# A scan stage with ScalarE's Silu and Softplus functions instead of chains of Exp and Ln

## The chip, the cores and the metric

The kernel runs on all 8 cores of one Trainium2 chip. The time is the device time of the slowest core, in microseconds (us). Each core works on its own images, all with one program.

## What is computed

The input has shape (32, 32, 56, 56). Four layers follow one another, each added to its input and each behind a group normalisation: a convolution of rank 4, a Mamba layer, a depthwise 5x5 convolution, and a scan of 1-d convolutions over rows and columns. The change lies in the second, whose core is

```python
def _mamba(x, W_in, conv_w, conv_b, W_x, W_dt, b_dt, A_log, D_skip, W_out):
    xz = x @ W_in.T
    xi, z = (xz[..., :d_inner], xz[..., d_inner:])
    xc = ...  # causal depthwise convolution of 4 taps over xi
    u = jax.nn.silu((xc + conv_b[:, None]).transpose(0, 2, 1))
    x_dbl = u @ W_x.T
    dt = jax.nn.softplus(x_dbl[..., :dt_rank] @ W_dt.T + b_dt)
    Bs, Cs = ...  # 16 states each
    A = -jnp.exp(A_log)

    def step(h, inp):
        dt_t, B_t, C_t, u_t = inp
        dA = jnp.exp(dt_t[..., None] * A)
        h = dA * h + (dt_t * u_t)[..., None] * B_t[:, None, :]
        return (h, jnp.einsum('bdn,bn->bd', h, C_t))
    ...
    y = ys.transpose(1, 0, 2) + u * D_skip
    return y * jax.nn.silu(z) @ W_out.T
```

It runs on two orderings of the channels (two branches), over 3136 positions.

## The kernel before

The Mamba layer is cut into 28 chunks (`J`): 7 pieces of 448 positions for each of 4 images. Chunk j is piece c = j // 4 of image q = j % 4. A chunk has 8 units u, each the states of one branch for 4 of the 16 state numbers, as 128 rows by two groups of 448. `gu` counts units through all chunks.

For each unit, ScalarE makes the decay factors exp(dt A) in two passes (`decay`, L1061) into one of two PSUM slots (`pairs[gu % 2]`), so the decays of unit gu may start only when scan gu-2 is done, and copies the carried state into the slot's first column (`put_in`, L1045). The input dt u B is made by `times_b`, on VectorE for units 0, 2, 3, 5, 6 (L1171) and on GpSimd for units 1, 4, 7 (L1256), into a ring of `DB_SLOTS` slots. VectorE runs the scan (L1185), GpSimd multiplies the states by C (`times_c`, L716), TensorE sums them over the state numbers (`add_states`, L878), VectorE gates with silu(z) (`gate`, L1158), TensorE projects out (L849) and ScalarE copies (`out_copy`, L1023).

B reaches `times_b` through TensorE: `spread_b` (L864) spreads one unit's rows over 128 partitions into the one bank `BK`. The next spread may start only when the bank is read, by VectorE itself or, for GpSimd's units, by ScalarE's `copy_b` (L1033). `SPREAD_ORDER` is the order of units in that bank. dt and dt u go through DRAM (`store_dd`, L755, then `spread`, L768, in four DMAs of 448 KB), C likewise (L736, L748); SP issues all of them in a fixed order.

The small inputs of a chunk are prepared ahead, in the gaps of the unit loops: TensorE makes xi and z (`uz`, L802 to L807), for chunk j+3 at unit 6 of chunk j. silu(v) is v / (1 + exp(-v)), computed as Exp (L940) on ScalarE, min and +1 (`silu_denominators`, L1150) on VectorE, Ln (L947), Exp with scale -1 (L954) on ScalarE, and the product (`silu`, L1139) on VectorE, all twice (u and z). TensorE projects dt (`dt_proj`, L814) and B and C (`bc_proj`, L823 and L825). softplus(x) is relu(x) + log(1 + exp(-|x|)) with the rounding of 1 + e made up for: Relu, Abs, Exp, two Identity passes and Ln (L962 to L988) on ScalarE, three adds (L1220, L1227, L1236) on GpSimd, which then makes dt u (`dtu`, L1243). All of ScalarE's functions are in one table set, loaded once at the start (L290). B is cut into three bf16 parts by `b_upper`, `b_middle`, `b_lower` (L1003 to L1015) with `minus_upper`, `minus_middle` (L832 to L839) on TensorE in between.

`Between` puts other work into the same loops: with q = 0 a normalisation of the layer's next input piece, with q = 1 (c >= 1) the projection and normalisation of a finished piece, with q = 2 and 3 (c >= 1) a quarter of a piece's depthwise matmuls (L1493), 30 of them in `D_SLOTS` slices at units 2 to 5, with ScalarE's copy (L1519) at unit 5.

Each engine runs its instructions strictly in the order of its program, and the order is written out by hand.

## Time and profile before

| what | value |
|---|---|
| median of 2 runs | 1123.39 us (1122.53 to 1124.26) |
| the profiled execution, its time | 1122.18 us |
| its span on the slowest core | 1120.4 us (the cores 1112.3 to 1120.4) |
| VectorE (DVE) busy | 799.9 us, 71% |
| ScalarE (ACT) busy | 773.2 us, 69% |
| GpSimd (POOL) busy | 699.7 us, 62% |
| TensorE (PE) busy | 869.0 us, 78% |
| first scan, last scan start | 155.8 us, 859.4 us |

The shares are means over stages with different limits. Before 156 us lies the first convolution, from 864 us on the rest of the depthwise layer and the row and column scans, in which VectorE and GpSimd are mostly idle; the scan stage in between is where the change works. PE's busy time is modelled, and its matmuls are pipelined. The number behind "x" is a count, and "<-" in a bracket names what ended the idle time ahead of an instruction.

### The profile page before, as it was taken

How to read it: one execution, taken by the hardware profiler on the slowest of the kernel's cores; microseconds unless marked ns; L12 is line 12 of the kernel's file. 1: busy time of each engine (PE TensorE's matmuls, PEld its weight loads, DVE VectorE, ACT ScalarE, POOL GpSimd, SP SyncE). 2: the span in 40 equal slices, each digit the busy share in tenths (PEclk: the TensorE clock that was granted, in tenths of full speed). 3: DMA queues.
4: the chain of work that ended last, by engine and by line, in shares of the span. 5: the costliest groups of instructions: out<-in, count | busy, mean ns of one | idle time of the engine just before them, and what ended most of it. 6: DMA issues, size and time to landing. Idle time of an engine off the chain costs nothing. (4 is left out here: it accounts for less than half of the span.)

```text
span 1120.4 us, 19358 instructions; the slowest of 8 cores (1112.3 to 1120.4 us)
## 1 busy us (share of the span) xinstructions
PE 869.0 (78%) x6733; PEld 356.9 (32%) x6733; DVE 799.9 (71%) x914; ACT 773.2 (69%) x1766; POOL 699.7 (62%) x494
## 2 busy tenths in 40 slices
PE   0998757767678778777866877677678889999995
PEld 0443211211122112212211222122122357767773
DVE  4253159899988999999899999999997732222222
ACT  1246668788877887787788778878853187654275
POOL 5100149899988999999999899999986200000001
PEclk9999757678867788888888888788878889999998
DMA  7800188878877787778778678877780100000001
GB/s 173 165 1 1 35 193 178 178 173 191 185 158 161 177 192 171 173 167 189 173 168 189 159 168 192 182 159 162 182 181 1 25 2 2 3 2 3 3 3 58
DMA packets 45364, 136.60 MB, mean 122 GB/s; under 512 B 12792, under 2 KB 18802, under 8 KB 45010
## 3 DMA queue, kind: packets, MB, share of 16 engines
q1 hardware_dynamic: 45266, 135.36, 53.7%
q8 instruction: 53, 0.87, 0.3%
q14 instruction: 45, 0.37, 0.1%
HBM read 107.81 MB, written 16.11 MB: 111 GB/s over the span
## 5 line engine op out<-in xcount | busy, mean ns | idle before, releaser
L1185 DVE TENSOR_TENSOR_SCAN a_arena<-k_pair,a_arena 128x898 f32<-128x898 f32 x224 | 448.6, 2016 | 18.4 <-ACT k_pair L1061 11.3
L716 POOL TENSOR_TENSOR a_arena<-a_arena 128x896 f32<-128x896 f32 x223 | 392.6, 1775 | 24.7 <-PE k_bank L878 17.1
L1061 ACT ACTIVATE k_pair<-a_arena,a_a_neg 128x448 f32<-128x448 f32 x448 | 265.1, 624 | 11.3 <-DVE a_arena L1185 10.1
L864 PE MATMUL k_bank<-a_B,a_sel 96*128 96x448 bf16 x224 | 101.2, 452 | 133.0 <-ACT a_BS L1033 89.5
L1171 DVE TENSOR_TENSOR a_arena<-k_bank,a_arena 128x896 f32<-128x896 f32 x140 | 150.5, 1075 | 20.8 <-PE k_bank L864 14.5
L1256 POOL TENSOR_TENSOR a_arena<-a_BS,a_arena 128x896 f32<-128x896 f32 x84 | 149.2, 1776 | 3.2 <-PE k_bank L878 2.3
L878 PE MATMUL k_bank<-a_arena,k_ksel 128*32 128x448 f32 x896 | 132.2, 672 | 23.6 <-POOL a_arena L716 22.0
L1812 POOL TENSOR_TENSOR d_OUT<-d_OUT,d_X3BC 128x896 f32<-128x896 f32 x3 | 6.3, 2084 | 220.8 <-ACT d_OUT L1946 220.8
L864 PEld LDWEIGHTS k_bank<-a_B,a_sel 96*128 96x128 bf16 x224 | 22.7, 101 | 289.0 <-ACT a_BS L1033 156.6
L1819 PE MATMUL k_bank<-d_warm 128*128 128x448 bf16 (+1 forms) x266 | 91.7, 374 | 0.0
L247 PE MATMUL k_bank<-a_arena 96*128 96x448 f32 x168 | 68.7, 565 | 28.5 <-DMA a_arena<-a_arena 27.8
L1493 PE MATMUL k_bank<-k_X,k_w_d 64*64 64x208 f32 (+7 forms) x414 | 90.0, 399 | 0.0
L312 ACT ACTIVATE k_X<-a_XH 32x112 f32<-32x112 f32 x112 | 45.2, 404 | 56.0 <-DVE a_XH L357 53.4
L2020 DVE TENSOR_TENSOR d_ROWS_T<-k_pair,d_ROWS_T 128x56 f32<-128x56 f32 x109 | 23.6, 216 | 77.2 <-PE k_pair L1870 77.2
L2020 DVE TENSOR_TENSOR d_COLS_T<-k_pair,d_COLS_T 128x56 f32<-128x56 f32 x109 | 23.6, 216 | 76.8 <-PE k_pair L1870 76.8
L1831 PE MATMUL k_pair<-d_BIASED,d_eye 128*64 128x56 f32 x872 | 63.4, 224 | 1.4 <-ACT d_BIASED L1919 1.4
L1033 ACT ACTIVATE a_BS<-k_bank 128x448 f32<-128x448 f32 x84 | 44.8, 533 | 26.9 <-PE k_bank L864 26.9
L1870 PE MATMUL k_pair<-d_COLS_T,d_wr 128*64 128x52 f32 (+1 forms) x1308 | 60.9, 228 | 0.0
L1870 PE MATMUL k_pair<-d_ROWS_T,d_wr 128*64 128x52 f32 (+1 forms) x1308 | 60.9, 228 | 0.0
L1493 PEld LDWEIGHTS k_bank<-k_X,k_w_d 64*64 64x64 f32 (+1 forms) x414 | 39.4, 161 | 54.8 <-issue 54.1
L814 PE MATMUL k_bank<-a_arena,a_w_dtp 128*128 128x448 f32 x56 | 50.0, 995 | 6.7 <-DVE a_arena L1139 6.7
L352 DVE TENSOR_TENSOR a_arena<-k_bank,a_arena 128x448 f32<-128x448 f32 x28 | 17.3, 624 | 52.5 <-PE k_bank L247 52.5
(196 smaller groups left out, 1465.3 us busy)
## 6 DMA issues: line engine op xcount, KB each, us to landing
a_arena<-c_scratch SPq DMA_DIRECT2D x224, 224.0 KB, 5.4
a_arena<-dd_scratch SPq DMA_DIRECT2D x108, 448.0 KB, 7.7
dd_scratch<-a_arena SPq DMA_DIRECT2D x28, 448.0 KB, 2.5
a_arena<-a_XH SPq DMA_DIRECT2D x112, 56.0 KB, 6.3
a_arena<-a_arena SPq DMA_DIRECT2D x12, 232.0 KB, 11.9
a_arena<-a_arena SPq DMA_DIRECT2D x12, 174.0 KB, 15.5
a_arena<-dd_scratch SPq DMA_DIRECT2D x8, 224.0 KB, 5.7
a_arena<-cw_scratch SPq DMA_DIRECT2D x4, 392.0 KB, 6.7
```

The lines of the kernel that those rows point to most:

```text
L247: ins = nc.tensor.matmul(CV[u % 3][:, 0:CHW], wconv[:, kw, :], stv[:, i, c * ROWS:(c + 1) * ROWS, kw:kw + W], start=(kw == 0), stop=(kw == 2))
L716: eng.tensor_tensor(HC[:, gu % 4, :, :], CS[:, g % C_SLOTS, gu % HALF_UNITS, :].unsqueeze(1).to_broadcast([P, DG, T]), HS[:, gu % UNITS_M, ...
L864: nc.tensor.matmul(BK[:, 0:T], sel[:, u, :], B3[:, k % 2, :], start=True, stop=True).then_inc(s_bsp, 1)
L878: ins = nc.tensor.matmul(Y[C * q:C * (q + 1), 0:T], ssum[:, :], HC[:, gu % 4, q % DG, :], start=False, stop=(pair % NG == NG - 1))
L1061: ins = nc.scalar.activation(decays(gu, dg), DDB[:, k % 2, br * DG + dg, 0, :], ACT.Exp, scale=a_neg[:, a:a + 1])
L1171: nc.vector.tensor_tensor(DB[:, gu % DB_SLOTS, :, 1:], BK[:, 0:T].unsqueeze(1).to_broadcast([P, DG, T]), DDB[:, k % 2, br * DG:(br + 1) * ...
L1185: nc.vector.tensor_tensor_scan(h, pairs[gu % 2][:, DA_AT:DA_AT + DG * T1], b, 0.0, ALU.mult, ALU.add).then_inc(s_scan, 1)
L1256: nc.gpsimd.tensor_tensor(DB[:, gu % DB_SLOTS, :, 1:], row.unsqueeze(1).to_broadcast([P, DG, T]), DDB[:, k % 2, br * DG:(br + 1) * DG, 1, ...
L1493: ins = nc.tensor.matmul(to[:, :, w0 * B:w1 * B], w_d[src, t, dst], rhs[:, :, (w0 + band) * B:(w1 + band) * B], start=(n == 0), stop=(n == ...
L1819: nc.tensor.matmul(IDLE[:, 0:width], warm[:, 0:P], warm[:, 0:width], start=True, stop=True)
L1831: nc.tensor.matmul(CV[n % 2][m0:m0 + HALF_M, 0:STEP], eye[:, m0:m0 + HALF_M], BIASED[:, p % 2, at:at + STEP], start=True, stop=False)
L1870: ins = nc.tensor.matmul(CV[n % 2][m0:m0 + HALF_M, lo * B:hi * B], w, buf[:, at + (lo + band) * B:at + (hi + band) * B], start=False, stop ...
```

## The change

silu becomes one pass of ScalarE's function Silu, softplus one pass of Softplus. These lie in table sets of their own, so `silus(j+2)` at unit 0 loads one set, makes both passes and `exp_set` loads the old set again; `softplus(j+2)` at unit 3 does the same. VectorE's `silu` and `silu_denominators` and three of GpSimd's four adds are gone. DD, where dt and dt u are kept for the store, gets two buffers, and the wait for the store is one chunk later. `put_in` serves two units at once; `DB_SLOTS` goes from 5 to 6.

The orders change: the B rows are spread in the order 1, 0, 2, 3, 4, 5, 7, 6, ScalarE's copies of them move (unit 4 at u = 2, unit 7 at u = 3, the next chunk's unit 1 at u = 5 instead of u = 7), `bc_proj` moves from u = 2 to u = 0, `minus_upper` from 4 to 2, `dtu` from 7 to 3, and the work of `Between` on TensorE starts at u = 3 instead of 2, with the depthwise matmuls in three slices instead of four. Its work on ScalarE and VectorE stays where it was.

```diff
+EXP_SET, SILU_SET, SOFTPLUS_SET = "natural_log_exp_and_others", "silu_and_others", "softplus"
...
-DB_SLOTS = 5
+DB_SLOTS = 6
...
-POOL_AT = {2: (0, POOL_UNITS[1]), 4: (0, POOL_UNITS[2]), 7: (1, POOL_UNITS[0])}
-SPREAD_AT = {0: ((0, 4), (0, 2)), 2: ((0, 7),), 6: ((1, 0),), 7: ((1, 1),)}
-SPREAD_ORDER = (0, 1, 4, 2, 3, 7, 5, 6)
+POOL_AT = {2: (0, POOL_UNITS[1]), 5: (0, POOL_UNITS[2]), 7: (1, POOL_UNITS[0])}
+SPREAD_ORDER = (1, 0, 2, 3, 4, 5, 7, 6)
...
-    DD = arena.cut(2, T)
+    DD = arena.cut(2, 2, T)
-    TEMPS = M.sb("TEMPS", [P, 6, T])
...
-            sp.dma_start(dd_dram[k % 2], DD[:, :, :]).then_inc(s_dst, 16)
+            sp.dma_start(dd_dram[k % 2], DD[:, k % 2, :, :]).then_inc(s_dst, 16)
...
-            ge(pe, s_ab, k)
+            ge(pe, s_dt, k)
...
-            if u == 0:
+            first = u == SPREAD_ORDER[0]
+            if first:
...
+        spread_b(1)
         dt_proj(1)
+        spread_b(0)
         uz(2)
-        spread_b(0)
-        spread_b(1)
         for j in range(J):
+            at = j * UNITS_M
             for u in range(UNITS_M):
-                for n, unit in SPREAD_AT.get(u, ()):
-                    spread_b((j + n) * UNITS_M + unit)
                 if u == 0:
+                    spread_b(at + 2)
                     dt_proj(j + 2)
-                if u == UZ_AT:
+                    bc_proj(j + 1)
+                if u == 1:
+                    if j > 0:
+                        add_states(j * NG - 1)
+                    spread_b(at + 3)
+                if u == 2:
+                    minus_upper(j + 1)
+                    spread_b(at + 4)
+                    out_proj(j - 1)
+                    spread_b(at + 5)
+                if u == 3:
+                    between.tensor(pe, j, u)
+                    spread_b(at + 7)
+                    skip_d(j)
+                if u == 4:
+                    spread_b(at + 6)
+                    add_states(j * NG)
+                    between.tensor(pe, j, u)
+                if u == 5:
+                    minus_middle(j + 1)
+                    add_states(j * NG + 1)
+                    between.tensor(pe, j, u)
+                    spread_b(at + UNITS_M + 1)
+                if u == 6:
+                    spread_b(at + UNITS_M)
                     between.tensor_done(pe, j)
                     uz(j + 3)
-                if u == 1:
-                    spread_b(j * UNITS_M + 3)
-                    if j > 0:
-                        add_states(j * NG - 1)
-                if u == 2:
-                    bc_proj(j + 1)
-                    spread_b(j * UNITS_M + 5)
-                    out_proj(j - 1)
-                if u == 3:
-                    skip_d(j)
-                    spread_b(j * UNITS_M + 6)
-                if u == 4:
-                    minus_upper(j + 1)
-                    add_states(j * NG)
-                if u == 5:
-                    add_states(j * NG + 1)
                 if u == 7:
                     add_states(j * NG + 2)
-                if u == 5:
-                    minus_middle(j + 1)
-                between.tensor(pe, j, u)
                 if j == J - 1 and u > UZ_AT - 1:
 
                     keep_warm(WARM_UNIT, UZ[1])
@@ -930,62 +915,29 @@
         keep_warm(WARM_GATE, UZ[1])
 
     def scalar(act):
...
-        def silu_exp(k):
+        def silus(k):
 
             if k >= J:
                 return
-            for n in range(2):
-                act.wait_ge(s_uz, 2 * k + n + 1)
-                ge(act, s_silu, 2 * (k - 1) + n + 1)
-                nc.scalar.activation(SE[:, n, :], UZ[n][:, 0:T], ACT.Exp, scale=-1.0, bias=minus_bias[:, n:n + 1]).then_inc(s_se, 1)
-
...
+            ge(act, s_sum, NG * (k - U_SLOTS) + 1)
+            ge(act, s_yg, k - Z_SLOTS + 1)
+            act.wait_ge(s_uz, 2 * k + 1)
+            nc.scalar.preload_act_table_set(SILU_SET)
+            nc.scalar.activation(U[:, k % U_SLOTS, :], UZ[0][:, 0:T], ACT.Silu, bias=conv_bias[:, 0:1]).then_inc(s_silu, 1)
+            act.wait_ge(s_uz, 2 * k + 2)
+            nc.scalar.activation(SZ[:, k % Z_SLOTS, :], UZ[1][:, 0:T], ACT.Silu, bias=vcol[:, 1:2]).then_inc(s_silu, 1)
+
+        def softplus(k):
             if k >= J:
-            act.wait_ge(s_q, k + 1)
-            nc.scalar.activation(SE[:, n, :], SE[:, n, :], ACT.Ln).then_inc(s_sl, 1)
...
-        def dt_raw(k):
-            if k >= J:
-                return
             act.wait_ge(s_dtp, k + 1)
-            ge(act, s_dt, k)
-            nc.scalar.activation(XR[:, :], DTP[:, 0:T], ACT.Relu, bias=b_dt[:, 0:1]).then_inc(s_xr, 1)
-            ge(act, s_lc, k)
-            nc.scalar.activation(EE, DTP[:, 0:T], ACT.Abs, bias=b_dt[:, 0:1]).then_inc(s_ab, 1)
...
+            ge(act, s_dst, 16 * (k - 1))
+            nc.scalar.preload_act_table_set(SOFTPLUS_SET)
+            nc.scalar.activation(DD[:, k % 2, 0, :], DTP[:, 0:T], ACT.Softplus, bias=b_dt[:, 0:1]).then_inc(s_dt, 1)
+
+        def exp_set(k):
+            if k < J:
+                nc.scalar.preload_act_table_set(EXP_SET)
...
-            ge(act, s_scan, gu - DB_SLOTS + 1)
+            ge(act, s_scan, gu - DB_SLOTS + 2)
-            nc.scalar.activation(DB[:, gu % DB_SLOTS, :, 0], CARRY[:, k % B, u, :], ACT.Copy).then_inc(s_in, 1)
+            slot = gu % DB_SLOTS
+            nc.scalar.activation(DB[:, slot:slot + 2, :, 0], CARRY[:, k % B, u:u + 2, :], ACT.Copy).then_inc(s_in, 1)
...
+        silus(0)
+        softplus(0)
         b_upper(0)
         c_copy(0)
...
+        silus(1)
+        copy_b(1)
+        softplus(1)
+        exp_set(0)
         put_in(0)
         decay(0)
-        copy_b(1)
         for j in range(J):
+            at = j * UNITS_M
             for u in range(UNITS_M):
-                gu = j * UNITS_M + u
                 if u == 0:
-                    silu_log(j + 2, 0)
-                    silu_log(j + 2, 1)
-                    silu_sigmoid(j + 2, 0)
-                    copy_b(gu + 4)
-                put_in(gu + 1)
-                decay(gu + 1)
-                if u == 0:
-                    silu_sigmoid(j + 2, 1)
+                    silus(j + 2)
+                    exp_set(j + 2)
+                if u == 3:
+                    softplus(j + 2)
+                    exp_set(j + 2)
+                if u % 2 == 1:
+                    put_in(at + u + 1)
+                decay(at + u + 1)
                 if u == 1:
-                    dt_raw(j + 2)
-                if u == 2:
-                    copy_b(gu + 5)
-                    sp_exp(j + 2)
                     c_copy(j + 1)
                     b_upper(j + 1)
+                if u == 2:
+                    copy_b(at + 4)
                 if u == 3:
                     out_copy(j - 1)
-                    sp_rounded(j + 2)
+                    copy_b(at + 7)
                 if u == 4:
                     b_middle(j + 1)
                 if u == 5:
                     b_lower(j + 1)
+                    copy_b(at + UNITS_M + 1)
                 between.scalar(act, j, u)
-                if u == 4:
-                    sp_negated(j + 2)
-                if u == 6:
-                    silu_exp(j + 3)
-                    sp_log(j + 2)
-                if u == 7:
-                    copy_b(gu + 2)
         out_copy(J - 1)
 
...
-            ge(v, s_sum, NG * (k - U_SLOTS) + 1)
-            ge(v, s_yg, k - Z_SLOTS + 1)
-            v.wait_ge(s_sg, 2 * k + n + 1)
-            to, bias = ((U[:, k % U_SLOTS, :], conv_bias[:, 0:1]), (SZ[:, k % Z_SLOTS, :], vcol[:, 1:2]))[n]
-            nc.vector.scalar_tensor_tensor(to, UZ[n][:, 0:T], bias, SE[:, n, :], ALU.add, ALU.mult).then_inc(s_silu, 1)
...
-            nc.vector.scalar_tensor_tensor(flat, flat, EXP_MAX, ones.to_broadcast([P, 2 * T]), ALU.min, ALU.add).then_inc(s_q, 1)
...
-            v.wait_ge(s_in, gu + 1)
+            v.wait_ge(s_in, gu // 2 + 1)
...
-                if u < 2:
-                    silu(j + 2, u)
-                if u == 7:
-                    silu_denominators(j + 3)
...
-        def sp_rest(k):
-            if k >= J:
-                return
-            pool.wait_ge(s_nv, k + 1)
-            nc.gpsimd.tensor_tensor(ER, VV, EE, ALU.add).then_inc(s_er, 1)
...
-            nc.gpsimd.tensor_tensor(DD[:, 0, :], XR[:, :], LL, ALU.add).then_inc(s_dt, 1)
...
         def dtu(k):
             if k >= J:
                 return
             pool.wait_ge(s_dt, k + 1)
             pool.wait_ge(s_silu, 2 * k + 1)
-            nc.gpsimd.tensor_tensor(DD[:, 1, :], DD[:, 0, :], U[:, k % U_SLOTS, :], ALU.mult).then_inc(s_dtu, 1)
+            ge(pool, s_dst, 16 * (k - 1))
+            nc.gpsimd.tensor_tensor(DD[:, k % 2, 1, :], DD[:, k % 2, 0, :], U[:, k % U_SLOTS, :], ALU.mult).then_inc(s_dtu, 1)
...
-                if u == 5:
-                    sp_rest(j + 2)
-                if u == 7:
-                    log_full(j + 2)
-                    dt_sum(j + 2)
+                if u == 3:
                     dtu(j + 2)
                 if u in POOL_AT:
                     ahead, unit = POOL_AT[u]
...
-D_SLOTS = 4
+D_SLOTS = 3
...
-            if u == 2:
-
-                pe.wait_ge(s_ab, min(j + 3, CHUNKS))
+            if u == 3:
+
+                pe.wait_ge(s_dt, min(j + 3, CHUNKS))
             if q == 0 and c + 1 < NCH:
-                if u == 2:
+                if u == 3:
                     n_center(c + 1)
-                if u == 3:
+                if u == 4:
                     n_variance(pe, c + 1)
-                if u == 4:
+                if u == 5:
                     n_again(pe, c + 1)
             if q == 1 and c >= 1:
...
-            if q >= 2 and c >= 1 and 2 <= u < 2 + D_SLOTS:
-                depthwise.tensor_rows(pe, D_ROWS[2 * (c - 1) + q - 2], u - 2, D_SLOTS)
+            if q >= 2 and c >= 1 and 3 <= u < 3 + D_SLOTS:
+                depthwise.tensor_rows(pe, D_ROWS[2 * (c - 1) + q - 2], u - 3, D_SLOTS)
```

## Rows read from the trace of the kernel before

**Rows 1.** Windows: one chunk each, of depthwise, normalisation and projection kind.

```profile
core 5: us, PE busy (x) PEld busy (x) DVE busy (x) ACT busy (x) POOL busy (x), PEclk, DMA share, GB/s
...
519.10:545.15 26.05, 20.81 (x105) 6.51 (x105) 23.63 (x18) 20.08 (x45) 22.60 (x18) 0.83 0.71 160
...
571.19:595.22 24.03, 17.77 (x81) 4.72 (x81) 23.74 (x20) 21.28 (x47) 23.87 (x18) 0.86 0.84 187
595.22:620.76 25.54, 17.81 (x81) 4.75 (x81) 25.40 (x25) 21.46 (x48) 25.13 (x18) 0.83 0.83 187
```

**Rows 2.** Timeline, DVE, depthwise chunk: start, duration in us, then line [idle before].

```profile
545.68 3.94 DVE L1185 TENSOR_TENSOR_SCAN a_arena<-k_pair,a_arena 128x898 f32<-128x898 f32 x2
...
555.99 2.03 DVE L1185 TENSOR_TENSOR_SCAN a_arena<-k_pair,a_arena 128x898 f32<-128x898 f32 x1 [0.54 <-ACT k_pair L1061]
559.14 1.09 DVE L1171 TENSOR_TENSOR a_arena<-k_bank,a_arena 128x896 f32<-128x896 f32 x1 [1.13 <-PE k_bank L864]
```

**Rows 3.** Timeline, PE, the same depthwise chunk.

```profile
550.50 1.02 PE L869 MATMUL k_bank<-a_arena,a_diag_d 128*128 128x448 f32 x2
551.36 0.35 PE L864 MATMUL k_bank<-a_B,a_sel 96*128 96x448 bf16 x1
551.65 1.64 PE L1493 MATMUL k_bank<-k_X,k_w_d 64*64 64x208 f32 x8
...
553.50 0.96 PE L878 MATMUL k_bank<-a_arena,k_ksel 128*32 128x448 f32 x8
```

**Rows 4.** Groups by line, DVE, 200 to 860 us: busy us, mean ns, idle before.

```profile
L1150 DVE SCALAR_TENSOR_TENSOR a_TEMPS<-a_TEMPS,k_bank 128x896 f32<-128x896 f32 x24 | 25.5, 1063 | 0.6 <-ACT a_TEMPS L940 0.6
L1139 DVE SCALAR_TENSOR_TENSOR a_arena<-k_bank,a_conv_bias,a_TEMPS 128x448 f32<-128x448 f32 x24 | 16.0, 667 | 0.0
L1158 DVE TENSOR_TENSOR a_TEMPS<-k_bank,a_arena 128x448 f32<-128x448 f32 x26 | 16.0, 614 | 0.5 <-PE k_bank L878 0.5
L1139 DVE SCALAR_TENSOR_TENSOR a_arena<-k_bank,a_vcol,a_TEMPS 128x448 f32<-128x448 f32 x24 | 15.8, 660 | 0.0
```

**Rows 5.** Timeline, POOL, lead-in: the last add and the first `dtu`.

```profile
137.44 1.13 POOL L1236 TENSOR_TENSOR a_arena<-a_TEMPS 128x448 f32<-128x448 f32 x1
138.65 1.13 POOL L1243 TENSOR_TENSOR a_arena<-a_arena 128x448 f32<-128x448 f32 x1
```

**Rows 6.** Groups by line, ACT, 200 to 860 us.

```profile
L1045 ACT ACTIVATE a_arena<-a_CARRY 128x2 f32<-128x2 f32 x208 | 40.9, 196 | 0.6
L940 ACT ACTIVATE a_TEMPS<-k_bank,a_minus_bias 128x448 f32<-128x448 f32 x48 | 30.3, 633 | 6.8 <-PE k_bank L802 3.3 <-PE k_bank L807 0.6
L954 ACT ACTIVATE a_TEMPS<-a_TEMPS 128x448 f32<-128x448 f32 x48 | 27.1, 565 | 0.0
...
L962 ACT ACTIVATE a_TEMPS<-k_bank,a_b_dt 128x448 f32<-128x448 f32 x24 | 14.9, 620 | 0.0
L988 ACT ACTIVATE a_TEMPS<-a_TEMPS 128x448 f32<-128x448 f32 x25 | 14.2, 567 | 0.0
```

**Rows 7.** Timeline, ACT, the start of the kernel: its only table load.

```profile
3.73 1.28 ACT L290 ACT_TABLE_LOAD   x1 [3.73 <-POOL a_XH L216]
5.02 0.39 ACT L292 ACTIVATE a_arena<-a_arena 56x224 f32<-56x224 f32 x1
```

**Rows 8.** Timeline, ACT, lead-in: first silu pass, last preparation ahead of decay 0, decay 0.

```profile
124.90 0.64 ACT L940 ACTIVATE a_TEMPS<-k_bank,a_minus_bias 128x448 f32<-128x448 f32 x1 [1.61 <-PE k_bank L805]
...
152.50 1.14 ACT L940 ACTIVATE a_TEMPS<-k_bank,a_minus_bias 128x448 f32<-128x448 f32 x2
...
153.62 1.19 ACT L1061 ACTIVATE k_pair<-a_arena,a_a_neg 128x448 f32<-128x448 f32 x2
```

**Rows 9.** Timeline, SP's queue, lead-in: the first dt store and spreads.

```profile
139.81 0.35 SPq L755 DMA_DIRECT2D dd_scratch<-a_arena  x1
142.32 3.59 SPq L768 DMA_DIRECT2D a_arena<-dd_scratch  x8
```

**Rows 10.** Timeline, DVE: the first scan.

```profile
155.85 2.03 DVE L1185 TENSOR_TENSOR_SCAN a_arena<-k_pair,a_arena 128x898 f32<-128x898 f32 x1
```

129 lines of the change are left out of this document (13 added, 116 removed).

## The prediction

> **What bounds the kernel now.** I read the cores' spans first (all eight within 1112 to 1120 us, so one core speaks for all), then the busy share by slice: VectorE and GpSimd are full from about 156 to 864 us, the scan stage, and the change touches only that stage. A table of windows of one chunk each comes next [rows 1]. It shows three kinds of chunk: with matmuls of the depthwise part (two of four, period 26.0 us), with a normalisation (24.0) and with a projection (25.5), mean 25.4. VectorE is busy 23.6 to 25.4 us of them: all of the second and third kind to within 0.3 us, but in a depthwise chunk 2.4 us are missing. ScalarE has 3 to 6 us free, GpSimd up to 3, TensorE 5. So VectorE sets the pace, helped in half of the chunks by waits. The timeline of VectorE in a depthwise chunk [rows 2] shows them: a scan waits for decay factors of ScalarE, a `times_b` for the B row that TensorE spreads. TensorE's timeline there [rows 3] is one unbroken run, in which two slices of depthwise matmuls lie ahead of what is waited for. The reader is to see that four engines in strict order are linked by short buffers: decays have two slots, the spread B row has one.
>
> **VectorE loses** per chunk one `silu_denominators` (1.063 us) and two `silu` (0.667 and 0.660) [rows 4]. Consecutive instructions overlap: two scans take 3.94 us where one takes 2.02 [rows 2], so 0.08 us less each. Removed: 1.063 + 0.667 + 0.660 - 0.24 = 2.15 us. Left: 21.5 us in a depthwise chunk, 21.6 with normalisation, 23.25 with projection.
>
> **GpSimd loses** three of four adds of 1.13 us [rows 5], leaving 22.6 to 25.2 minus 3.3 = 19.3 to 21.9. It gives cover, not time. `dtu` moves from unit 7 to unit 3 and its store with it; the store stands behind the second C spread in SP's order and ahead of the next chunk's spread, as before. Nothing is late for it.
>
> **ScalarE loses** six silu passes (two each of 0.633, about 0.57 and 0.565), Relu and Abs of 0.62, four passes of about 0.57, and four of eight `put_in` (0.196) [rows 6]: 3.5 + 1.24 + 2.3 + 0.8 = 7.8 us of durations, less about 0.08 of overlap for each of 16, 6.5 us. **It gains** three function passes and four table loads. The trace shows no Silu or Softplus. Below is Exp out of PSUM with a bias at 0.633 and Relu at 0.62 [rows 6]; even at twice that a chunk would gain 1.9 us. I take 0.62, since two different functions agree, so 1.8 us. The only table load of the trace takes 1.28 us and the next instruction starts 0.01 us behind it [rows 7]; nothing ran ahead of it, so what emptying the engine costs is not seen. Below nothing but this 1.28 is possible; above, it could be as long again, 2.57. I take 1.28 + 0.1 for the lost overlap, 5.5 us per chunk. Net +0.8: ScalarE has 20.9 us in a depthwise chunk, 22.1 in the others [rows 1]. It is then as full as VectorE, and in the normalisation chunk fuller.
>
> The Trainium skill (ScalarE: Activation LUTs, What ACT_TABLE_LOAD costs) adds 1.38 us of drain to the 1.28 and counts 2.66 us for every switch. By the row the sum is 5.5 us per chunk, by the page 10.6; the row shows no gap behind the load, and nothing of what lies ahead.
>
> **Where the stretches lie.** Time zero is the start of scan 0, VectorE without waits: scan 1.94, `times_b` 0.98 to 1.0, gate 0.54 [rows 2, 4]. Scan 6 of the chunk before ends at -2.9, and `decay(0)` may start only then, ending at -1.75. Behind it stands the silu stretch: load 1.28, two passes 1.2, load 1.28, 0.1, to 2.1. `decay(1)` ends at 3.25, scan 1 wants it at 2.9: 0.35 us late. Decays 2 and 3 and three copies fill ScalarE to 7.6; the softplus stretch (1.28 + 0.62 + 1.28 + 0.1) ends at 10.9, `decay(4)` with its `put_in` at 12.15 where scan 4 wants it at 11.25. So the front half of a chunk loses about 0.9 us.
>
> **TensorE's new order** comes next. The B row of unit 7 follows `times_b(5)`, which ends at 12.05. Behind it, before the rows of units 1 and 0 of the next chunk: spread 0.4, `skip_d` 0.9, spread 0.3, `add_states` 0.9, depthwise slice 2.0, 0.3, 0.9, slice 2.0, spread 0.35, ScalarE's copy 0.55, spread 0.4 [rows 3] (eight of its 30 matmuls take 1.64 - 0.09, so ten 1.95; the copy is taken as a ScalarE pass of 0.57, the 0.3 are `minus_middle`, taken as a spread). That is 9.3 us, so `times_b(0)` starts at 21.4, ends at 22.4, and scan 7 ends at 24.3. Without this VectorE would be there at 21.9. What the early spread buys (unit 1 copied at unit 5, not 7) is paid because it stands behind the third slice. Depthwise chunk: 24.2. With normalisation there are no slices, but Square, Ln and Exp (1.7 us) go between `decay(4)` and `decay(6)`, which comes at 18.3 where 17.0 + 0.6 is wanted: 21.6 + 0.9 + 0.7 = 23.2, say 23.4. With projection 23.25 + 0.9 = 24.15, say 24.3. Mean of four: (24.2 + 24.2 + 23.4 + 24.3) / 4 = 24.0, against 25.4: 1.4 us. 26 chunks have this work (the last two prepare nothing): 36 us.
>
> Spreads of dt and C are started as before. The DMA share times the period is 18.5 to 21.7 us [rows 1]; this hides under 24, and would show if the chunk fell under 22. DB's sixth slot and the paired `put_in` cost nothing: VectorE waits for their semaphore one copy earlier.
>
> **Lead-in.** From the first silu pass to the end of the first `dtu` are 124.90 to 139.8 [rows 5, 8], 14.9 us. Now load, pass, projection (ends at about 129), load, pass, `dtu`: about 132.2. This saves 7.6 us, but chunk 1's chain stands ahead of decay 0 too (its last pass is at 152.50 now, decay 0 at 153.62 [rows 8]), and its five scalar passes with waits in between shrink to load, two passes, copy, load, pass, load. I put decay 0 at 143 instead of 153.6 and the first scan at 144.5 instead of 155.85 [rows 10]: 11 us. The dt spread, issued 2.5 us behind its store [rows 9], is issued at 135 and lands by 142, just in time.
>
> **Sum**: the profiled execution took 1122.2 us (span 1120.4), 1.2 below the median of 1123.4. 1122 - 36 - 11 = 1075.
>
> **Rivals.** (A) Waits vanish as the old depthwise waits did in other chunks [rows 1]: VectorE's own (21.5 x 2 + 21.6 + 23.25) / 4 = 22.0 plus 0.4. 26 x 3.0 + 11 = 89, 1033 us. Against it are ScalarE's 22.1 and DMA's 21.7. Chance 0.15. (B) The new order eats the gain: one more late handover of a microsecond per chunk, say `copy_b(7)` or the uz projection, waiting behind a table load, makes it 25.0. 26 x 0.4 + 11 gives 1101, and up to 1125. For it: PE's runs and two-slot decays; against it: before, half the chunks had no wait at all. Chance 0.15. (C) Slower: the switch costs twice its row. ScalarE's chunk, 20.9 or 22.1 now, is then on mean 21.5 + 5.2 = 26.7, plus 0.9 of waits for VectorE and PE: 27.5, so 26 x 2.1 = 55 us more, and the lead-in with its five loads saves 5, not 11: 1172 us. It decides from the point where ScalarE's chunk passes 25.4, that is 1.38 + (25.4 - 0.9 - 21.5) / 4 = 2.1 us per switch. For it: the trace never shows a load behind running work. Against: no gap after it. Chance 0.16; this is the skill's rule above, whose 2.66 would give about 1183. (D) The functions do not come as one pass, or a matmul stretch at a lower clock stretches PE's 9.3 us to 12: within 2% or slower, 0.04.
>
> **Numbers.** My forecast (1050 to 1097) has 0.5. A measurement of this kernel can tell about 2%, so 1101 to 1146 is "same". Faster 0.69 (forecast and A, and a little of the ground between), same 0.14 (most of B), slower 0.17. The range leaves out C and the end of A: 1035 to 1120.
>
> **What would show it.** Table loads: 28 + 28 + 53 = 109 beside the first, at 1.28 us, with the next pass right behind (C falls) and the distance from the pass before. VectorE: no line for silu; idle before scans by ScalarE grown to some 20 us, before `times_b` by the spread of B to some 25. Windows of chunks near 24.2, 23.4, 24.3. First scan near 144.5. It is wrong if a gap stands around each load, if GpSimd or a DMA ends VectorE's waits, or if depthwise chunks are not the ones with most idle time.

## The result and the profile after

| | before | after |
|---|---|---|
| time, median (range), us | 1122.86 (1118.6 to 1129.11), 10 runs | 1131.74 (1128.56 to 1143.79), 11 runs |
| ratio, 95% interval | | 1.0077 (1.0059 to 1.0095) |
| span of the profiled core, us | 1120.4 | 1129.5 |
| first gate, last gate, us | 187.97, 863.68 | 180.87, 872.81 |

Executions in which the cores of one half of the chip show a lower granted clock and take longer count in medians and ranges, but not in the ratios. The gates (the line that multiplies a finished chunk by silu(z)) mark the chunks. Between the two profiled cores the first gate comes 7.1 us earlier and the last 9.1 later, so the 27 periods between, forecast 36 us shorter, are 16.2 us longer. The two cores do not start the stage at the same time, so the means over all eight cores are the better measure: first gate 10.4 us earlier, last gate 10.7 later, 21.1 us more in between. Behind the last gate both profiled cores take 256.7 us. The page of the changed kernel, its head and groups (columns as in [rows 4]):

```profile
PE 871.9 (77%) x6733; PEld 364.8 (32%) x6733; DVE 735.6 (65%) x827; ACT 787.6 (70%) x1511; POOL 701.2 (62%) x410
...
L695 POOL TENSOR_TENSOR a_arena<-a_arena 128x896 f32<-128x896 f32 x223 | 463.9, 2087 | 53.1 <-PE k_bank L858 32.3
...
L1078 DVE TENSOR_TENSOR a_arena<-k_bank,a_arena 128x896 f32<-128x896 f32 x140 | 150.4, 1075 | 82.4 <-issue 32.5
L1131 POOL TENSOR_TENSOR a_arena<-a_BS,a_arena 128x896 f32<-128x896 f32 x84 | 174.9, 2082 | 6.8 <-issue 5.2
...
L940 ACT ACT_TABLE_LOAD x53 | 68.0, 1283 | 0.9
```

Two things stand out. GpSimd's multiplications (L695 is `times_c`, L1131 its `times_b`) are the same instructions as before on the same shapes, and take 2087 and 2082 ns where before they took 1775. And VectorE sits idle 82 us ahead of its own `times_b` (L1078).

Windows of the changed kernel from gate to gate (columns as in [rows 1]), for a projection chunk, two depthwise chunks and a normalisation chunk:

```profile
596.80:623.95 27.15, 19.38 (x81) 5.10 (x81) 23.46 (x21) 22.27 (x39) 24.38 (x15) 0.79 0.85 185
623.95:650.24 26.29, 20.65 (x105) 7.10 (x105) 21.27 (x15) 20.71 (x37) 23.96 (x15) 0.82 0.78 171
650.24:677.04 26.80, 21.17 (x105) 7.09 (x105) 21.28 (x16) 20.78 (x37) 23.95 (x15) 0.82 0.72 166
677.04:702.42 25.38, 18.66 (x81) 5.11 (x81) 21.86 (x16) 21.96 (x39) 23.68 (x15) 0.80 0.56 132
```

VectorE's work is what was forecast (21.3 us in a depthwise, 21.9 in a normalisation and 23.5 in a projection chunk, against 21.5, 21.6 and 23.25), ScalarE's too (20.7 in a depthwise and 22.0 to 22.3 in the other chunks, against 20.9 and 22.1). The periods are not. Means over 20 such windows of each kernel, five of a kind, worked out from them:

| period (VectorE's idle share of it), us | normalisation | projection | depthwise, first | depthwise, second |
|---|---|---|---|---|
| before | 24.1 (0.3) | 25.5 (0.1) | 26.1 (2.5) | 26.2 (2.5) |
| forecast | 23.4 | 24.3 | 24.2 | 24.2 |
| after | 25.4 (3.5) | 26.4 (2.9) | 26.1 (4.8) | 26.4 (5.1) |

Where VectorE idles, in the timeline of VectorE over one depthwise chunk and the normalisation chunk behind it (start, duration, then the wait in brackets):

```profile
656.10 2.03 DVE L1092 TENSOR_TENSOR_SCAN a_arena<-k_pair,a_arena 128x898 f32<-128x898 f32 x1 [0.41 <-ACT k_pair L1014]
658.78 1.09 DVE L1078 TENSOR_TENSOR a_arena<-k_bank,a_arena 128x896 f32<-128x896 f32 x1 [0.65 <-PE k_bank L844]
...
667.08 1.09 DVE L1078 TENSOR_TENSOR a_arena<-k_bank,a_arena 128x896 f32<-128x896 f32 x1 [3.36 <-issue]
...
674.11 2.03 DVE L1092 TENSOR_TENSOR_SCAN a_arena<-k_pair,a_arena 128x898 f32<-128x898 f32 x1 [1.11 <-ACT k_pair L1014]
...
690.50 0.69 DVE L412 SCALAR_TENSOR_TENSOR a_XH<-k_bank,a_shift,k_norm_temps 128x448 f32<-128x448 f32 x1 [1.90 <-ACT k_norm_temps L326]
```

These are scan 4 and scan 1 waiting for `decay` (0.41 and 1.11), `times_b(6)` for its B row (0.65), the turn of the depthwise chunk (from here on, "the turn" is the stretch from `times_b(5)` to `times_b(0)` of the next chunk), where `times_b(0)` waits 3.36 us, and in the normalisation chunk 1.90 us for Exp. The profile names no releaser ("issue") for the 3.36 us; the B row that `times_b(0)` needs is spread at 666.62 in the rows below and ends at 666.98, just ahead of it. TensorE in the same depthwise chunk:

```profile
649.67 0.36 PE L811 MATMUL k_bank<-a_B,a_minus_eye 32*32 32x448 bf16 x1 [2.31 <-ACT a_B L955]
...
653.52 2.69 PE L1358 MATMUL k_bank<-k_X,k_w_d 128*128 128x224 f32 x10 [1.11 <-ACT a_arena L936]
656.15 0.55 PE L844 MATMUL k_bank<-a_B,a_sel 96*128 96x448 bf16 x1
656.51 1.86 PE L849 MATMUL k_bank<-a_arena,a_diag_d 128*128 128x448 f32 x2
...
658.67 1.66 PE L858 MATMUL k_bank<-a_arena,k_ksel 128*32 128x448 f32 x8
660.26 2.21 PE L1358 MATMUL k_bank<-k_X,k_w_d 128*128 128x224 f32 x10
...
662.69 0.96 PE L858 MATMUL k_bank<-a_arena,k_ksel 128*32 128x448 f32 x8
663.58 2.21 PE L1358 MATMUL k_bank<-k_X,k_w_d 64*64 64x208 f32 x10
665.63 0.35 PE L844 MATMUL k_bank<-a_B,a_sel 96*128 96x448 bf16 x1
666.62 0.36 PE L844 MATMUL k_bank<-a_B,a_sel 96*128 96x448 bf16 x1 [0.64 <-ACT a_BS L985]
```

The run is unbroken again, but its first part goes at half the clock: eight matmuls of `add_states` take 1.66 us at 658.67 and 0.96 at 662.69, `skip_d` 1.86 where it took 1.02 before [rows 3]. In windows with the columns of [rows 1] the granted clock, PEclk, is the third number from the end (1.00 is 2.4 GHz, 0.50 is 1.2); first the depthwise chunk of [rows 3], then the one above:

```profile
541.00:549.00 8.00, 6.75 (x38) 1.42 (x36) 7.75 (x7) 6.26 (x15) 8.00 (x7) 0.50 0.82 195
550.00:559.00 9.00, 8.89 (x51) 3.15 (x49) 7.47 (x5) 4.92 (x12) 8.28 (x7) 1.00 0.78 176
```

```profile
655.70:660.26 4.56, 4.56 (x17) 0.96 (x13) 3.51 (x3) 4.21 (x9) 3.28 (x4) 0.51 0.40 87
660.26:667.08 6.82, 6.18 (x36) 2.52 (x33) 3.46 (x3) 1.59 (x4) 6.54 (x4) 1.00 0.88 236
```

So the kernel before has its stretch at 1.2 GHz too, some 10 us in such a chunk, but it ends at 549.7, ahead of `skip_d` (550.50); in the changed kernel it lasts until 660.2, and `skip_d`, the spread of unit 6 and the first sums lie in it. The mean granted clock of the cores is about the same (0.844 to 0.856 before, 0.850 to 0.860 after); what changed is which matmuls the slow stretch covers. It is so in nearly all chunks, as the groups of `skip_d` from 200 to 860 us show (ns are those of one of its two matmuls; before, then after):

```profile
L869 PE MATMUL k_bank<-a_arena,a_diag_d 128*128 128x448 f32 x52 | 28.4, 629 | 16.0 <-ACT k_XM L1023 15.8
```

```profile
L849 PE MATMUL k_bank<-a_arena,a_diag_d 128*128 128x448 f32 x51 | 45.2, 988 | 1.3 <-ACT k_XM L975 1.0
```

ScalarE's loads in the same stretch:

```profile
651.54 1.28 ACT L935 ACT_TABLE_LOAD   x1
652.83 0.63 ACT L936 ACTIVATE a_arena<-k_bank,a_b_dt 128x448 f32<-128x448 f32 x1
653.48 1.28 ACT L940 ACT_TABLE_LOAD   x1
654.78 0.21 ACT L998 ACTIVATE a_arena<-a_CARRY 128x4 f32<-128x4 f32 x1
```

The second load starts 0.02 us behind a pass and the next instruction 0.02 behind the load: 1.28 us and no more, with work ahead of it too. Softplus takes 0.63, and so does Silu.

At the turn ScalarE is held up as well. It waits for the spread of the next chunk's unit 1 ahead of `copy_b`, and `decay(0)`, whose slot had been free since scan 6 ended at 663.7, starts at 667.91:

```profile
666.02 0.54 ACT L985 ACTIVATE a_BS<-k_bank 128x448 f32<-128x448 f32 x1 [2.69 <-PE k_bank L844]
...
667.91 1.19 ACT L1014 ACTIVATE k_pair<-a_arena,a_a_neg 128x448 f32<-128x448 f32 x2
```

Behind it stands the silu stretch, so the turn of one chunk is also why scan 1 of the next waits 1.11 us.

### The profile page after: what moved, and what is told of

Same layout as the page of the kernel before. It is cut to its first block and busy times, and to the rows that moved or that the text cites. A ratio compares the mean times of both kernels' runs of the same rounds, so it can differ in the third digit from the quotient of the medians.

```text
span 1129.5 us, 18685 instructions; the slowest of 8 cores (1125.3 to 1129.5 us)
## 1 busy us (share of the span) xinstructions
PE 871.9 (77%) x6733; PEld 364.8 (32%) x6733; DVE 735.6 (65%) x827; ACT 787.6 (70%) x1511; POOL 701.2 (62%) x410
## 5 line engine op out<-in xcount | busy, mean ns | idle before, releaser
L695 POOL TENSOR_TENSOR a_arena<-a_arena 128x896 f32<-128x896 f32 x223 | 463.9, 2087 | 53.1 <-PE k_bank L858 32.3
L1014 ACT ACTIVATE k_pair<-a_arena,a_a_neg 128x448 f32<-128x448 f32 x448 | 265.5, 625 | 19.3 <-DVE a_arena L1092 16.8
L1078 DVE TENSOR_TENSOR a_arena<-k_bank,a_arena 128x896 f32<-128x896 f32 x140 | 150.4, 1075 | 82.4 <-issue 32.5
L1131 POOL TENSOR_TENSOR a_arena<-a_BS,a_arena 128x896 f32<-128x896 f32 x84 | 174.9, 2082 | 6.8 <-issue 5.2
L858 PE MATMUL k_bank<-a_arena,k_ksel 128*32 128x448 f32 x896 | 127.5, 646 | 42.2 <-POOL a_arena L695 40.8
L1677 POOL TENSOR_TENSOR d_OUT<-d_OUT,d_X3BC 128x896 f32<-128x896 f32 x3 | 6.3, 2088 | 220.8 <-ACT d_OUT L1811 220.8
L1358 PE MATMUL k_bank<-k_X,k_w_d 64*64 64x208 f32 (+7 forms) x414 | 95.0, 435 | 10.6 <-ACT a_arena L936 10.6
L1885 DVE TENSOR_TENSOR d_ROWS_T<-k_pair,d_ROWS_T 128x56 f32<-128x56 f32 x109 | 23.6, 217 | 77.1 <-PE k_pair L1735 77.1
L1885 DVE TENSOR_TENSOR d_COLS_T<-k_pair,d_COLS_T 128x56 f32<-128x56 f32 x109 | 23.6, 217 | 76.8 <-PE k_pair L1735 76.8
L1358 PEld LDWEIGHTS k_bank<-k_X,k_w_d 64*64 64x64 f32 (+1 forms) x414 | 44.5, 180 | 70.7 <-issue 52.8
L858 PEld LDWEIGHTS k_bank<-a_arena,k_ksel 128*32 128x32 f32 x896 | 19.2, 117 | 117.0 <-POOL a_arena L695 70.7
```

Source lines behind the costliest of these rows:

```text
L695: eng.tensor_tensor(HC[:, gu % 4, :, :], CS[:, g % C_SLOTS, gu % HALF_UNITS, :].unsqueeze(1).to_broadcast([P, DG, T]), HS[:, gu % UNITS_M, ...
L858: ins = nc.tensor.matmul(Y[C * q:C * (q + 1), 0:T], ssum[:, :], HC[:, gu % 4, q % DG, :], start=False, stop=(pair % NG == NG - 1))
L1014: ins = nc.scalar.activation(decays(gu, dg), DDB[:, k % 2, br * DG + dg, 0, :], ACT.Exp, scale=a_neg[:, a:a + 1])
L1078: nc.vector.tensor_tensor(DB[:, gu % DB_SLOTS, :, 1:], BK[:, 0:T].unsqueeze(1).to_broadcast([P, DG, T]), DDB[:, k % 2, br * DG:(br + 1) * ...
L1131: nc.gpsimd.tensor_tensor(DB[:, gu % DB_SLOTS, :, 1:], row.unsqueeze(1).to_broadcast([P, DG, T]), DDB[:, k % 2, br * DG:(br + 1) * DG, 1, ...
L1358: ins = nc.tensor.matmul(to[:, :, w0 * B:w1 * B], w_d[src, t, dst], rhs[:, :, (w0 + band) * B:(w1 + band) * B], start=(n == 0), stop=(n == ...
```

## The experiments

Each is compared with the kernel before, run on the same chip beside it (medians 1121.5 to 1125.3). Where two changed kernels from different chips are compared, the difference of medians is given; the one by ratios lies up to 4 us away.

**GpSimd's slower multiplications: e1 to e4.** The new DD and DB tiles move all that is cut behind them in the arena. Reckoned modulo 16 bytes from the sizes of the tiles, the C rows and dt*u stood at 8 before, the B row at 0, and of the two rows of states one at 12 and one at 0; now C and dt*u stand at 0, the rest as before. The tiles were moved on by a few unused floats:

```diff
+    arena.at += 2                      # e1; 1 in e3, 3 in e4
     DDB = arena.cut(2, QUADS, 2 * T)
...
     CS = arena.cut(C_SLOTS, HALF_UNITS, T)
+    arena.at += 14                     # 16 in all
```

> The changed kernel with its dt and C copies (DDB and CS, two inputs of GpSimd's multiplications) 8 bytes higher in SBUF; nothing else moves. Theory A (start addresses): all 308 multiplications of GpSimd took 2.09 us in the changed kernel and 1.775 us before, and what they have in common is that DDB and CS went from 8 to 0 bytes past a multiple of 16; shifted back they take 1.78 us, GpSimd loses 11 x 0.31 = 3.4 us per chunk, and the kernel comes to 1085 to 1110 us. Theory B (company): GpSimd is slower because of what now runs beside it (other functions and table loads on ScalarE, a VectorE with gaps); then the shift does nothing: 2.09 us, about 1131 us. Theory C: addresses set the duration, but GpSimd is not what the changed kernel waits for (TensorE and ScalarE are): 1.78 us, and still 1120 to 1131 us.

> The kernel before with DDB and CS 8 bytes higher, so that they stand as in the changed kernel, on a multiple of 16. Theory A (start addresses): GpSimd's 308 multiplications take 2.09 instead of 1.775 us, its chunk grows from about 24.4 to 27.8 us and it becomes the bound: 1123 + 28 x 2.5 = about 1190 us. Theory B (company): nothing changes, 1.775 us and 1123 us.

Measured: e1 1127.57 us, ratio 1.0038 (1.0004 to 1.0071); e2, the kernel before with the same 8 bytes, 1179.91, ratio 1.0468 (1.0374 to 1.0562). The groups of POOL, first e1, then e2:

```profile
L697 POOL TENSOR_TENSOR a_arena<-a_arena 128x896 f32<-128x896 f32 x223 | 394.7, 1775 | 135.5 <-PE k_bank L860 65.4 <-DVE a_arena L1094 65.1 <-DMA a_arena<-c_scratch 2.5
```

```profile
L718 POOL TENSOR_TENSOR a_arena<-a_arena 128x896 f32<-128x896 f32 x223 | 462.5, 2092 | 1.4 <-DVE a_arena L1187 1.4
```

The address alone sets the duration, both ways. In the kernel before it costs 57 us: GpSimd idled 24.7 us in all ahead of these multiplications, and in e2 1.4. In the changed kernel, whose GpSimd had been relieved of three adds, it costs only 4 (1131.74 against 1127.57, the two intervals of the ratio overlapping): theory C of e1.

> The changed kernel with DDB and CS 4 bytes higher (4 past a multiple of 16). If what counts is that the start is no multiple of 16, 1.78 us; if only an 8-byte offset does it, 2.09 us; theory B gives 2.09 us.

> The changed kernel with DDB and CS 12 bytes higher (12 past a multiple of 16, where the states HS start too). If what counts is the distance between the two inputs, times_c (both at 12) differs from GpSimd's times_b (0 and 12); if only the position of DDB and CS counts, both have one duration, 1.78 or 2.09 us. Theory B gives 2.09 us for both.

One run each, 1130.56 us both. By 4 bytes `times_c` takes 1926 ns and `times_b` 1773; by 12, 1942 and 2088, so it is the distance of the inputs that counts, the first case of e4. In all cases seen the start of the second input less that of the first, mod 16 bytes, was 4 or 8 for a fast row of 448 and 0 or 12 for a slow one; `times_c` has two rows whose distance shifts by 4 bytes (449 floats a row), so it can be half fast. All later kernels have the 8 bytes unless said.

**The table loads: e5, e6.** Silu and Softplus replaced by Relu (the output is another), all four loads of the loop and the five of the lead-in gone; in e6 only Softplus and its loads.

```diff
-            nc.scalar.preload_act_table_set(SILU_SET)
-            nc.scalar.activation(U[...], UZ[0][:, 0:T], ACT.Silu, bias=...)
+            nc.scalar.activation(U[...], UZ[0][:, 0:T], ACT.Relu, bias=...)
```

> The shifted changed kernel (GpSimd at 1.775 us, 1127.6 us) without any table load in the scan stage: Silu and Softplus are replaced by Relu, a pass of the same shape that every set has, so silu and softplus are not computed; 104 loads in the chunk loops and 5 in the lead-in are gone, 5.1 us of ScalarE per chunk. Theory L (ScalarE's stretches set the pace): VectorE's waits for decays and for Ln and Exp go, chunks fall from 25.2 to 27.1 us to about 22 to 23, 1127.6 - 26 x 3.2 - 6 = about 1040 us. Theory P (TensorE's order sets it): only the 0.4 and 0.6 us in front of scans go, the 3.4 us ahead of times_b(0) in depthwise chunks stay, 1127.6 - 26 x 1 - 6 = about 1095 us.

> The same with only the softplus stretch without its two loads (Softplus replaced by Relu, so softplus is not computed; Silu and its loads stay). Theory L: 2.57 us off ScalarE's chain ahead of decay 4 and of everything on TensorE that waits for softplus; if this stretch is the costly one, most of what the run without any load gives, about 1065 us; if both cost alike, half, about 1085 us. Theory P: 1110 us or more.

e5: 1088.76 us, ratio 0.9673 (0.9624 to 0.9722), 39 less than e1. That lies between theory L (1040) and theory P (1095), nearer P. The first gate does not move (176.4 us on the mean of the cores, 176.7 in e1), so it is the 104 loads of the loop, 133 us of ScalarE's time, that cost 39, 1.5 us a chunk; periods fall to 23.6 (normalisation), 25.6 (projection), 23.8 and 23.6 (depthwise). Not all of it need be ScalarE's time: without the loads the granted clock is higher too (0.869 to 0.884 by core against 0.852 to 0.862), and a matmul of `skip_d` takes 715 to 794 ns by core, against 978 to 996. How much of the 39 us comes by that way is not known. Even free switches would not have brought 1075. e6: 1118.1 (1111.99 to 1124.21, two runs), and its profile shows why it doesn't settle: the same program, core by core, in two paces.

```profile
core 2: 1086.5 us, clock 0.886
...
core 5: 1122.3 us, clock 0.852
```

On core 2 `skip_d` takes 719 ns on average, on core 5 809; VectorE waits ahead of `times_b` 39 and 62 us. Pace and granted clock go together; which is the cause these rows can't say.

**TensorE's run at the turn: e7 to e11, e15, e17.**

```diff
                     spread_b(at + 7)
-                    skip_d(j)                        # e7
                 if u == 4:
                     spread_b(at + 6)
+                    skip_d(j)                        # e7
...
-                    between.tensor(pe, j, u)         # e8, depthwise chunks only
                     spread_b(at + UNITS_M + 1)
                 if u == 6:
                     spread_b(at + UNITS_M)
+                    between.tensor(pe, j, 5)         # e8; the copy of the rows goes to unit 6
```

> The shifted changed kernel with one move on TensorE: skip_d behind the spread of unit 6 instead of ahead of it. All chunks show 0.65 us of VectorE waiting for that spread before times_b(6), and the granted clock makes skip_d 1.86 us there. If TensorE's order is on the path (theory P), 0.65 us x 26 = 17 us go, about 1111 us; if the time comes back at the next wait (ScalarE's Ln, or the slices in front of unit 1's spread), which theory L and theory P's second half both say, 1120 us or more.

> The shifted changed kernel; in the depthwise chunks the two B rows of the next chunk (units 1 and 0) are spread ahead of the third slice of depthwise matmuls, not behind it, and ScalarE's copy of the slice's result goes behind decay 7. Theory P: the 3.4 us of waiting ahead of times_b(0) shrink by the slice's 2.2 us in 11 chunks and ScalarE's decay 7 comes earlier too: 11 x 2.2 to 11 x 3 = 24 to 33 us less, about 1100 us. Theory L: ScalarE is behind by its own work, the wait turns up at the next scan, 1120 us or more.

e7: 1157.49, ratio 1.0278 (1.0249 to 1.0306), 30 us worse by one move, where a gain of 17 us or little change was expected. The wait of 0.65 us at `times_b(6)` is gone, and the timeline of VectorE shows what came for it at the turn:

```profile
654.00 1.09 DVE L1080 TENSOR_TENSOR a_arena<-k_bank,a_arena 128x896 f32<-128x896 f32 x1 [5.49 <-issue]
```

In e7 the spread of unit 6 has nothing beside which ScalarE's copy of unit 7 could run, and TensorE waits 0.64 us for it; and the granted clock stays at 0.50 until 5.5 us ahead of the last spread, in the changed kernel's chunk above until 6.4, so the second slice takes 2.88 us instead of 2.21.

e8: 1115.81, ratio 0.9904 (0.9874 to 0.9934), 12 us better, where theory P gave 24 to 33.

In e9 `b_upper` goes ahead of `put_in` and `decay` at unit 1, to take away the 2.31 us that TensorE waits for it ahead of the half-clock stretch; e10 is e8 and e9 together, e11 the same without the 8 bytes.

> The shifted changed kernel (1127.6 us) with b_upper, a 0.54 us copy on ScalarE, ahead of decay 2 instead of behind it and behind c_copy. TensorE idles 2.4 us for it in each chunk (minus_upper), its longest idle, and its matmuls run at the lower clock from then on for about 9 us: skip_d takes 1.86 us instead of 1.0, a spread 0.56 instead of 0.36. Theory K (that idle brings the lower clock, and the lower clock makes TensorE's run between times_b(5) and the next chunk's rows 11.4 us where I had 9.3): the idle falls to about 1 us, most of that run stays at the upper level, skip_d near 1.0 us, and 1 to 2.1 us per chunk go, 1075 to 1100 us. Theory N (only the order counts; the next spread waits for times_b(3) of VectorE anyway, 0.6 us later): skip_d stays at 1.86, 1122 to 1130 us.

> The same move together with the two B rows ahead of the third slice (that alone gave 1115.8 us). Theory K: both gains, 1065 to 1090 us. Theory N: 1110 to 1117 us.

> As the one before, with DDB and CS where the changed kernel has them, so that GpSimd's multiplications take 2.09 us and its chunk 23.7 to 24.2 us of work. If GpSimd's slowness is hidden only because TensorE and ScalarE are later still, it shows here: with theory K, 15 to 35 us more than with the shift; with theory N, 3 to 5 us, as in the changed kernel.

e9: 1129.67, ratio 1.0073 (1.0053 to 1.0093). Groups of PE from 200 to 860 us, e1 and then e9:

```profile
L851 PE MATMUL k_bank<-a_arena,a_diag_d 128*128 128x448 f32 x52 | 46.4, 996 | 1.2 <-ACT k_XM L977 1.0
...
L813 PE MATMUL k_bank<-a_B,a_minus_eye 32*32 32x448 bf16 x25 | 10.1, 404 | 43.2 <-ACT a_B L957 43.1
```

```profile
L846 PE MATMUL k_bank<-a_B,a_sel 96*128 96x448 bf16 x203 | 92.7, 457 | 89.4 <-DVE a_arena L1081 64.9 <-ACT a_BS L987 15.9 <-ACT a_B L969 8.7
L851 PE MATMUL k_bank<-a_arena,a_diag_d 128*128 128x448 f32 x52 | 46.7, 1001 | 2.0 <-ACT k_XM L977 1.4
...
L813 PE MATMUL k_bank<-a_B,a_minus_eye 32*32 32x448 bf16 x24 | 9.7, 406 | 7.5 <-ACT a_B L957 7.5
```

The wait went from 43 to 7.5 us and came back one instruction on, ahead of the next spread, for VectorE (32.9 to 64.9); a matmul of `skip_d` stayed at 1001 ns. So e9 moved TensorE's idle time ahead of the run and hardly shortened it, and whether that idle time brings the low clock is not tested by it. What sets where the slow stretch lies stays open. e10: 1116.48, ratio 0.9955 (0.994 to 0.9969), no better than e8; e11: 1127.49, 1.0045 (1.002 to 1.007), so GpSimd's slowness costs 11 us there, more than the 3 to 5 of theory N and less than the 15 of theory K.

In e15 the third slice, in its old place, is cut from ten matmuls to two (the rows come out wrong; a first form of this edit, e14, gave no time); e17 puts two slices behind the spreads.

> The shifted kernel with the third slice of the depthwise rows in the 12 chunks that have one cut from ten matmuls to its last, in its old place ahead of the spread of the next unit 1: 2.0 us of TensorE work less in each (the rows come out wrong). Theory T (TensorE's run from times_b(5) to the spread of the next unit 0 ends the wait at the chunk's turn): 12 x 2.0 = 24 us less than 1127.6, 1104 +- 6, against 12 us by the mere move of that slice. Rival (the move gained for another reason, the later copy of the rows on ScalarE, and the slice itself costs nothing): 1122 to 1128.

> A candidate: the shifted kernel with the second and the third slice of the depthwise chunks both behind the spread of the next unit 0, the copy of the rows at unit 7, and the wait for it and the next input projection behind the last sums of the chunk. By theory T the run of TensorE at the turn is 4.4 us shorter in 12 chunks; the wait there is 2.8 to 3.9 us, so up to 40 us less than 1127.6, unless the next wait (the input projection, now behind both slices, for the Silu passes at the head of the next chunk) takes its place: then 1115 to 1130, and the wait shows on ScalarE ahead of the Silu passes. I take 1105 +- 12.

e15: 1098.01, ratio 0.9794 (0.9759 to 0.9828), 29.6 us less than e1 where 24 were expected from 12 chunks. Windows, two depthwise chunks and a normalisation chunk:

```profile
603.24:627.09 23.85, 18.13 (x97) 6.46 (x97) 21.27 (x16) 20.70 (x37) 20.55 (x15) 0.86 0.82 188
627.09:650.95 23.86, 18.12 (x97) 6.46 (x97) 21.27 (x16) 20.77 (x37) 20.59 (x15) 0.86 0.79 185
650.95:676.36 25.41, 18.73 (x81) 5.17 (x81) 21.86 (x16) 22.07 (x39) 20.58 (x15) 0.80 0.63 151
```

23.85 against some 26.3 in e1, and the other kinds hardly moved (25.4 and 26.0 on average, 25.2 and 26.5 in e1). The run at the turn sets the period of a depthwise chunk. How much of it was taken away is another matter. The slice lost 1.56 us, not 2.0, since two matmuls remain:

```profile
615.19 0.65 PE L1361 MATMUL k_bank<-k_X,k_w_d 128*128 128x224 f32 x2
```

From the end of `times_b(5)` to `times_b(0)` it is 8.4 us in this chunk (608.7 to 617.1), against 11.4 in e1. The other half of these 3.0 us is mostly clock: 2.4 GHz is granted from 610.4 on, some 1.7 us behind the end of `times_b(5)` where it was 4.5 in the changed kernel, so the sums behind `skip_d` take 0.96 us and not 1.66.

e17: 1114.36, ratio 0.993 (0.9908 to 0.9951), no better than e8: what is moved behind the spreads is not gone, and VectorE's waits for `decay` grew from 23.6 to 41.8 us.

**What VectorE's relief is worth: e12, e13, e16.** e12 is e5 and e8 together. e13 puts the three removed passes back on a scratch tile that nobody reads, at their old places; e16 puts them behind the work of units 5 and 6.

```diff
                 between.vector(v, j, u)
+                if u < 2: silu_again(u)              # e16: both at u == 5
+                if u == 7: denominators_again()      # e16: at u == 6
```

> The arena shifted by 8 bytes, no table load in the loop (Silu and Softplus replaced by Relu, which needs no table of its own; the output is another) and the third slice of the depthwise chunks behind the spreads of the next units 1 and 0. The question is how the two costs add: the table loads are worth 39 us alone (1127.6 to 1088.8), the move 12 us alone (1127.6 to 1115.8). Theory S (the two stand at different places of a chunk: the loads delay decays in the first half, the slices delay the spread at the chunk's turn): they add, 1077 +- 5, and the wait of times_b(0) of the next chunk ahead of it falls from 28.8 us (12 times) to under 12. Theory O (one delay covers the other; whichever is left sets the period): 1085 to 1089, no gain beyond the loads.

> The shifted kernel with the three VectorE passes that the change removed put back in their old places, on a scratch tile that nothing else reads: two 128x448 behind the scans of units 0 and 1 and one 128x896 behind unit 7, about 2.4 us a chunk and 60 us in all; no other engine waits for them. Theory V (the prediction's: VectorE's busy time sets the period, what it is relieved of is gained): 1127.6 plus 50 to 60, about 1182. Theory W (VectorE waits in the changed kernel about as long as it was relieved, since the period is set by the waits for the spread and for the decays): the added passes lie largely in its idle time, 1130 to 1145.

> The same three VectorE passes as in e13 (61 us dearer than the shifted kernel), with the two 128x448 behind the scan of unit 5 and the 128x896 behind that of unit 6, after times_b(5) and ahead of the wait for the spread of the next unit 0. Theory P (a chunk's period is VectorE's own stretch from times_b(0) to times_b(5) plus TensorE's run from there to the spread of the next unit 0, beside which VectorE waits 2.8 to 3.9 us in the depthwise chunks and about 2 in the others): the passes lie in the wait, hidden in 12 chunks and in part in the others, 1128 to 1150. Theory V (VectorE's busy time sets the period wherever the work stands): 1188 as in e13.

e12: 1077.66, ratio 0.9599 (0.9568 to 0.9629): 39 and 12 us add (1127.6 to 1077.7; by the ratios some 7 us are missing from the sum), so loads and turn cost for the most part at different places. e13: 1188.31, ratio 1.0585 (1.0556 to 1.0614), 61 us more than e1, as if VectorE had no slack, though it idles some 4 us a chunk. That is near what theory V, the prediction's own, gave (1182). e16: 1180.45, ratio 1.0532 (1.0477 to 1.0586), where at most 1150 was expected. By kind (means as above), for e1, e13 and e16:

| period (VectorE's busy time in it), us | normalisation | projection | depthwise, first | depthwise, second |
|---|---|---|---|---|
| e1 | 25.2 (21.9) | 26.5 (23.5) | 26.0 (21.3) | 26.5 (21.3) |
| e13 | 28.2 (24.6) | 30.2 (27.0) | 27.2 (23.4) | 27.0 (23.4) |
| e16 | 28.3 (24.8) | 29.2 (26.2) | 26.5 (25.4) | 26.9 (25.9) |

In depthwise chunks e16 hides 4 us and more of VectorE's work for 0.4 to 0.5 us of period: there the wait at the turn is free time. In the others both pay in full. In those chunks the wait stands ahead of the pass that needs Exp, and e16's passes stand behind that pass, so they lay in no wait; my expectation had missed that. e13 also shows a collision: passes of VectorE with both inputs in SBUF and multiplications of GpSimd stretch one another, VectorE first, then GpSimd:

```profile
590.92 1.07 DVE L1075 SCALAR_TENSOR_TENSOR a_SCR<-a_SCR 128x896 f32<-128x896 f32 x1
...
618.62 1.69 DVE L1075 SCALAR_TENSOR_TENSOR a_SCR<-a_SCR 128x896 f32<-128x896 f32 x1
```

```profile
609.28 1.77 POOL L697 TENSOR_TENSOR a_arena<-a_arena 128x896 f32<-128x896 f32 x1 [2.52 <-PE k_bank L860]
...
619.33 2.62 POOL L697 TENSOR_TENSOR a_arena<-a_arena 128x896 f32<-128x896 f32 x1
```

So part of the 61 and 53 us is this collision, and they are upper bounds for the removed work, one of whose inputs was in PSUM [rows 4].

**The wait for Exp: e18, e19.** In the other 12 chunks the variance goes ahead of the two sums of unit 4; e19 adds e8.

```diff
                     spread_b(at + 6)
+                    if j % B < 2: between.tensor(pe, j, u)
                     add_states(j * NG)
-                    between.tensor(pe, j, u)
+                    if j % B >= 2: between.tensor(pe, j, u)
```

> The shifted kernel; in the 12 chunks that carry a normalisation or a projection the variance matmuls go ahead of the two sums of unit 4 instead of behind them (1.66 to 1.72 us at 1.2 GHz in the shifted kernel's row). In these chunks VectorE waits 1.8 to 2.8 us for the chain spread of unit 6, sums, variance, Ln, Exp. Theory N (that chain, which starts at times_b(5), sets the period of these chunks: 25.2 and 26.5 us): 12 x 1.7 = 20 us less than 1127.6, 1107 +- 5, and their periods fall to about 23.6 and 24.9. Rival (the sums, 1.7 us later, delay GpSimd's next multiplication, which waits for them 2.5 us there already, and with it the next sums): half or nothing is gained, 1117 to 1130, and GpSimd's wait for them grows.

> Both moves, the candidate of the study: the variance ahead of the sums in 12 chunks and the third slice behind the spreads of the next units in the other 12 (1115.8 alone). By theories T and N they lie in different chunks and add: 1115.8 less 20, 1096 +- 8, below both kernels. By the rival of e18 it stays at 1108 to 1116.

e18: 1122.94, ratio 0.9983 (0.9948 to 1.0017), 4.6 us less than e1 of the 20 expected. e19: 1116.75, 0.9904 (0.987 to 0.9938), the same as e8. The wait did shrink, from 2.79 us to 1.17 in a projection chunk of e18. ScalarE in that chunk:

```profile
605.64 1.20 ACT L1019 ACTIVATE k_pair<-a_arena,a_a_neg 128x448 f32<-128x448 f32 x2 [1.38 <-DVE a_arena L1097]
606.86 1.28 ACT L930 ACT_TABLE_LOAD   x1
608.15 0.63 ACT L931 ACTIVATE a_arena<-k_bank,a_conv_bias 128x448 f32<-128x448 f32 x1
...
609.33 1.28 ACT L945 ACT_TABLE_LOAD   x1
610.62 1.19 ACT L1019 ACTIVATE k_pair<-a_arena,a_a_neg 128x448 f32<-128x448 f32 x2
```

ScalarE now waits 1.38 us for a scan to free its slot, `decay(0)` follows, and the 3.8 us of the silu stretch (two loads, two passes) stand between it and `decay(1)`. Over 200 to 860 us ScalarE's waits for scans grew from 14.8 to 24.0 us, those of scans for decays only from 23.6 to 25.6, and TensorE's sums, now behind the variance, wait for GpSimd 24.4 instead of 14.2 us. By the time it is the rival of e18; its sign, GpSimd's wait for the sums, grew only from 61.0 to 66.4 us. Which of these waits took the gain was not tested.

## Why the prediction was wrong

The forecast was 1075; 1131.74 is above its range of 1035 to 1120. The engines' work and the lead-in came as forecast, but for GpSimd. What failed is the sum of waits that makes a period: TensorE's run at the turn was priced at 9.3 us and took 11.4, ScalarE's `decay(0)` was taken to start when scan 6 ends and started 4.2 us later, and the wait for Exp in the other chunks was priced at 0.7 us and took 1.8 to 2.8. Each kind of chunk came out 1.9 to 2.2 us longer than forecast. By its own steps:

- **VectorE loses 2.15 us a chunk**: right in busy time. It became idle time instead of speed.
- **GpSimd "gives cover, not time"**: the cover was taken back. Its multiplications were taken to stay as they were, 1.775 us; they take 2.09, so a chunk keeps it 23.5 to 24.4 us, not 19.3 to 21.9 (in e1, with 1.775, it is 20.6). The change to DD and DB slots moved addresses, a step that the prediction did not have. Worth 4 us here (e1), 11 beside e10's orders (e11).
- **ScalarE +0.8, loads 1.28 each**: right, to 0.2 us. Rival C and the 2.66 us of the Trainium skill (ScalarE: Activation LUTs, What ACT_TABLE_LOAD costs) need a gap at each load; the rows show 0.02 us on either side, and the measurement decides.
- **Front half, 0.9 us of stalls**: mis-sized. The wait for `decay(1)` was put at 0.35 and measured 1.11 behind a depthwise chunk, 0.56 behind a normalisation chunk; that for `decay(4)`, put at 0.55, measured 0.41. The step that failed is "scan 6 ends, and `decay(0)` may start": at the turn shown ScalarE stood waiting for TensorE's spread, and `decay(0)` started 4.2 us behind scan 6. From the start of scan 0 to the end of `times_b(5)` it was 12.5 us against 12.05. All loads together cost 1.5 us a chunk (e5).
- **TensorE's run of 9.3 us**: this term failed most clearly for the depthwise chunks. From the end of `times_b(5)` (655.7) to `times_b(0)` (667.08) are 11.4 us. (The terms as listed add up to 9.0, not 9.3; that slip is small beside the miss.) The working took `skip_d` at 0.9, the sums at 0.9, slices at 2.0; `skip_d` took 1.86, the first sums 1.66, the second, back at 2.4 GHz, 0.96, the slices 2.21. It also let the run start at once, where the first slice, itself held up 1.11 us by Softplus, kept TensorE until 0.46 us later. Every duration came from rows at 2.4 GHz, though the same trace has the sums at 1.72 us a few rows earlier; here the first part goes at 1.2. Rival D named this with 12 us, at a chance of 0.04. e15 shows that this run sets the period: 3.0 us off it in the chunk shown, and the periods of the two depthwise chunks fell by 1.8 and 2.7.
- **Normalisation 23.4, projection 24.3**: 25.4 and 26.4. 0.7 us was put down for Square, Ln and Exp as ScalarE's work; the wait is 1.8 to 2.8 us, for a chain from `times_b(5)` by spread, sums (1.72, half clock) and variance to Exp. That chain was not in the working. Shortening it (e18) bought 4.6 us of the 20 expected; the waits for the slots of the decays, which grew, are the likely reason, not a tested one.
- **Lead-in 11 us**: right. On the mean of the eight cores the first scan starts at 144.7 us against 156.8, 12.1 earlier; the forecast was 144.5. Between the two profiled cores it is 8.6 (147.26 against 155.85), since the lead-in began 4.3 us later on this one. From the first silu load it took 18.1 us to the first scan, against 30.95 from the first silu pass before.
- **Rival B** (a late handover a chunk eats the gain, 1101 to 1125) was the right kind, yet there are four or five handovers and they add to more than was won.

In sum: shifted kernel 1127.6; with the slice moved 1115.8; with no loads 1088.8; with both 1077.7. Without switches the time lies within the 1050 to 1097 of the forecast, and only with the changed turn as well is it near 1075. The other way round, giving VectorE its passes back costs at most 61 us: the relief was needed to stand still. That the waits at the loads and at the turn cost the time is shown by these runs; why the half-clock stretch lies where it does, and so how the loads' 39 us divide between ScalarE's time and TensorE's clock, stays open.

## What to carry to other kernels

Where engines in strict order are linked by buffers of one or two slots, an engine that is relieved need not shorten the loop, even where it seems full; follow the chain from its last write in a stretch to its next read, and price that chain with durations at the clock of that place, from the slowest row of each instruction. A change of tile sizes moves every address behind it: compare durations of instructions that nobody touched first. And a table switch costs its 1.28 us only where something waits, here at most 39 of 133 us; so a place where the decays are ahead should make it cheaper, which no run here tried.

## What was new in the hardware

- A GpSimd multiplication of 128x896 f32 takes 1.775 or 2.09 us by where its second input starts against the first, mod 16 bytes (e1 to e4).
- VectorE's passes with both inputs in SBUF and GpSimd's multiplications stretch one another: 1.07 to 1.69 and 1.77 to 2.62 us (e13). VectorE's scans and PSUM multiplications beside GpSimd's show none of it.
- The stretch at 1.2 GHz can move within a loop while the mean granted clock stays: a matmul of `skip_d` took 629 ns before and 988 after, at 0.844 and 0.850 on the profiled cores. A chain must be priced with the clock of its place.
- The granted clock of cores that run one program can differ (0.852 to 0.892 in e6), and their spans with it (1122 to 1087 us).
